# Paced gathers, a sixth table looked up on TensorE, and halves added by GpSimd, in a recommendation tower

**Profile.** One profiled execution on the slowest core, in us unless ns is written; L12 is line 12 of the kernel. 1 busy time (PEld: TensorE's weight loads), 2 busy tenths in 40 slices (PEclk: granted clock), 3 DMA queues, 4 the chain that ended last, 5 costly groups with the idle time before them and its releaser, 6 DMA issues.

```text
span 186.4 us, 3161 instructions
## 1 busy us (share of the span) xinstructions
PE 158.2 (85%) x1200; PEld 88.7 (48%) x1200; DVE 120.6 (65%) x329; ACT 79.9 (43%) x144; POOL 96.0 (51%) x106
## 2 busy tenths in 40 slices
PE   0189799988698998999944999899988999599995
PEld 0127125765583543444533564455534744366465
DVE  2699994669779999989996485528631881412100
ACT  2169998674404664663401324334432213121320
POOL 2620778700008777787777777777877774000000
PEclk9999955996859999999998799999999999999996
DMA  6999999999999389821111111111111111000000
GB/s 164 407 409 438 432 414 386 425 341 319 315 222 195 76 346 349 355 55 28 25 28 30 24 29 28 28 21 28 32 23 26 30 28 25 0 0 0 0 0 2
DMA packets 6878, 28.34 MB, mean 152 GB/s; under 512 B 2448, under 2 KB 2800, under 8 KB 5200
## 3 DMA queue, kind: packets, MB, share of 16 engines
q1 hardware_dynamic: 3024, 21.32, 28.7%
q0 software_dynamic: 3616, 6.36, 16.3%
q10 hardware_dynamic: 224, 0.47, 0.8%
HBM read 28.14 MB, written 0.01 MB: 151 GB/s over the span
## 4 chain that ended last, share of the span: by engine, by line
POOL 40%; PE 25%; issue 14%; DVE 8%; ACT 6%; DMA 4%; POOLq 1%; SPq 0%; DVEq 0%
POOL slots L348 15%; POOL rows L348 9%; POOL feat_rows L348 8%; POOL prods L348 8%; PE psL L767 6%; PE psD L744 5%; PE psH L828 5%; PE psL L840 4%; PE psH L818 4%; ACT area L407 4%; DMA q_sb<-in_qconst 3%; PE psD L748 2%; DMA slots<-in_big,ids_sb 1%; DVE prods L546 1%; ACT feat_rows L397 1%
## 5 line engine op out<-in xcount | busy, mean ns | idle before, releaser
L818 PE MATMUL psH<-mask_z,w_sb 128*128 128x512 f32 x128 | 61.3, 607 | 0.0
L348 POOL DMA_INDIRECT rows<-in_big,ids_sb x32 | 31.6, 989 | 40.3 <-PE psL L767 19.2
L348 POOL DMA_INDIRECT slots<-in_big,ids_sb x32 | 30.4, 949 | 9.8 <-issue 9.8
L818 PEld LDWEIGHTS psH<-mask_z,w_sb 128*128 128x128 f32 x128 | 23.8, 194 | 22.6 <-issue 18.9
L828 PE MATMUL psH<-lot,w_sb 128*128 128x512 f32 x64 | 29.1, 592 | 0.0
L672 DVE TENSOR_TENSOR lot<-psH,lot 128x512 f32<-128x512 f32 x16 | 11.1, 692 | 27.4 <-PE psH L818 27.2
L465 ACT ACTIVATE lot<-lot 128x512 f32<-128x512 f32 x16 | 10.1, 630 | 31.1 <-DVE lot L672 31.1
L744 PE MATMUL psD<-featAT,hotc_sb 96*128 96x512 bf16 x44 | 19.6, 533 | 3.6 <-ACT lot L407 1.5
L563 DVE TENSOR_REDUCE msums<-slots 128x49 f32<-128x3136 f32 x6 | 20.4, 3411 | 0.0
L434 ACT ACTIVATE mask_z<-psZ 128x512 f32<-128x512 f32 x16 | 9.5, 595 | 25.2 <-PE psZ L795 25.2
L579 DVE SCALAR_TENSOR_TENSOR psL<-q_sb,lom,psL 128x98 f32<-128x98 f32 x80 | 19.9, 321 | 0.0
(11 more groups left out here) (71 smaller groups left out, 278.9 us busy)
## 6 DMA issues: line engine op xcount, KB each, us to landing
slots<-in_mid SPq DMA_DIRECT2D x8, 1568.0 KB, 23.0
lot<-in_small SPq DMA_DIRECT2D x4, 1568.0 KB, 13.2
slots<-in_mid POOLq DMA_DIRECT2D x2, 1568.0 KB, 23.8
w_sb<-in_w SPq DMA_DIRECT2D x1, 1024.0 KB
rows<-in_big,ids_sb POOLq DMA_INDIRECT x32, 5.8
w_sb<-in_w SPq DMA_DIRECT2D x1, 512.0 KB, 23.5
slots<-in_big,ids_sb POOLq DMA_INDIRECT x32, 2.5
hotc_sb<-in_hotc ACTq DMA_DIRECT2D x1, 384.0 KB, 4.9
```

Of the source, the lines that this page charges most:

```text
L348: pool.indirect_dma_start(out=rows[:, f, t, :] if f < NFIRST else rows_last[t // GT][:, f - NFIRST, t % GT, :], out_offset=None, in_=big[f ...
L818: last = t_.matmul(psH[:, n % 2, :], w1_sb[:, k0 + c, m * P:(m + 1) * P], zT[:, u % 2, c, :], start=(c == 0), stop=(c == KE - 1))
```

**Starting point.**

| what | value |
|---|---|
| time, median of 3 runs | 189.07 us (188.9 to 189.64) |
| profiled execution: its time, its span | 188.22 us, 186.4 us |
| TensorE matmul busy | 158.2 us (85%) |
| VectorE busy | 120.6 us (65%) |
| GpSimd busy | 96.0 us (51%) |
| ScalarE busy | 79.9 us (43%) |
| mean granted clock of TensorE | 0.927 |
| 96 gathers, about 0.95 us of GpSimd each (page, 4 lines) | 92 us |

**Reference program.**

```python
e = jnp.stack([tbl_0[ids[:, 0]], ..., tbl_31[ids[:, 31]]], axis=1)   # (2048, 32, 64)
s = jnp.sum(e, axis=-1)
z = s[:, ROW] * s[:, COL]                                            # 496 pairs
h = jnp.concatenate([z, dense_ctx], axis=1)                          # 496 + 16
h = jnp.maximum(h @ W_top1 + b_top1, 0.0)                            # 512 -> 512
h = jnp.maximum(h @ W_top2 + b_top2, 0.0)                            # 512 -> 256
y = h @ W_top3
```

**Change tried.** A sixth middle table is loaded and looked up, and five tables instead of six are gathered (80 gathers). Gathers go out four at a time, one field of one group, each four behind a count of finished distance matmuls or finished dense steps of TensorE. For tables 0 and 1 both halves are loaded into slots of their own, and GpSimd adds the second to the first with a tensor_tensor; the slots are dealt anew, and later loads wait for these additions. `mid_take` writes its unread product to a bf16 buffer in SBUF instead of back to PSUM. Two buffers are shared (`mrest` lies over `wide` and `wrest`).

```diff
-NMID = 5
+NMID = 6
 NFIRST = 2
-HOT_RING = 10
+HOT_RING = 12
-SLOTS_OF = ((0,), (1,), (2, 3), (4, 0), (1, 2))
+SLOTS_OF = ((0,), (2,), (4, 1), (3, 0), (2, 4), (1, 3))
+HALF_OF = (1, 3)
...
 def late_hot(g, m):
     j = HOT_RING + g * NMID + m
-    return [j] if g < GROUPS - 2 else []
+    return [] if g >= GROUPS - 2 else [j] if m < MT1 else [j, j + 1]
-TAKES_BESIDE = ((0, 1), (2, 3), (4,), ())
+TAKES_BESIDE = ((0, 1), (2, 3), (4, 5), ())
...
             for k in ADDED:
                 sp.dma_start(slots[:, SLOTS_OF[k][0], :], mids[k][:, 0, :]).then_inc(d_mid[k][0], 16)
+                sp.dma_start(slots[:, HALF_OF[k], :], mids[k][:, 1, :]).then_inc(d_half[k], 16)
...
+            sp.wait_ge(featT_done, len(FEAT_BANKS))
             mid_half(2, 0)
+            sp.wait_ge(halves_added, 1)
             mid_half(2, 1)
-            sp.wait_ge(featT_done, len(FEAT_BANKS))
+            sp.wait_ge(halves_added, 2)
             mid_half(3, 0)
-            sp.wait_ge(mid_summed, pieces(0) + 1)
-            mid_half(3, 1)
-            sp.wait_ge(mid_summed, pieces(1) + 1)
-            mid_half(4, 0)
-            sp.wait_ge(mid_summed, pieces(2) + 1)
-            mid_half(4, 1)
+            places = [(3, 1)] + [(k, i) for k in range(4, NMID) for i in (0, 1)]
+            for n, (k, i) in enumerate(places):
+                sp.wait_ge(mid_summed, n + 1)
+                mid_half(k, i)
...
             def add_half_rows(k):
                 pool.wait_ge(d_mid[k][0], 16)
-                pool.dma_start(slots[:, SLOTS_OF[k][0], :], mids[k][:, 1, :], accum_op=ALU.add,
-                               max_dma_last_dim=2 * SLOT).then_inc(d_added[k], 16)
-            def first_rows(g, t0, t1):
-                for t in range(g * GT + t0, g * GT + t1):
-                    for f in range(NFIRST):
-                        gather(f, t)
-            first_rows(0, 0, 2)
+                pool.wait_ge(d_half[k], 16)
+                x, y = slots[:, SLOTS_OF[k][0], :], slots[:, HALF_OF[k], :]
+                pool.tensor_tensor(x, x, y, ALU.add).then_inc(halves_added, 1)
+            def four(f, g):
+                for t in range(g * GT, (g + 1) * GT):
+                    gather(f, t)
+            four(0, 0)
             pool.wait_ge(featT_done, len(FEAT_BANKS))
-            first_rows(0, 2, GT)
-            first_rows(1, 0, GT)
+            four(1, 0)
+            pool.wait_ge(dist_done, 24)
+            four(0, 1)
+            pool.wait_ge(dist_done, 33)
+            four(1, 1)
             for k in ADDED:
                 add_half_rows(k)
             pool.wait_ge(picked, SMALL_PICKS)
-            first_rows(2, 0, GT)
-            first_rows(3, 0, GT)
+            step = 0
+            for g in (2, 3):
+                for f in range(NFIRST):
+                    if step:
+                        pool.wait_ge(h_done, step)
+                    four(f, g)
+                    step += 2
             for g in range(GROUPS):
...
                     pool.wait_ge(mid_summed, pieces(NMID))
+                    step = l1_done(GROUPS - 1) + 1
                 for f in range(NFIRST, NBIG):
-                    for t in range(g * GT, (g + 1) * GT):
-                        gather(f, t)
+                    pool.wait_ge(h_done, step if g >= 2 else min(step, l1_done(GROUPS - 1)))
+                    four(f, g)
+                    step += 2
...
                 if k in ADDED:
-                    dve.wait_ge(d_added[k], 16)
+                    dve.wait_ge(halves_added, k + 1)
...
                 dve.wait_ge(picked, n + 1)
+                dve.wait_ge(taken, n - 1)
                 for t in range(GT):
                     tile = g * GT + t
-                    x = psL[:, n % 2, t * QM:(t + 1) * QM]
-                    last = v.scalar_tensor_tensor(out=x, in0=iota, scalar=lom[:, tile, k:k + 1], in1=x,
+                    last = v.scalar_tensor_tensor(out=unread[:, n % 2, t, :], in0=iota, scalar=lom[:, tile, k:k + 1],
+                                                  in1=psL[:, n % 2, t * QM:(t + 1) * QM],
                                                   op0=ALU.is_equal, op1=ALU.mult,
                                                   accum_out=s[:, tile, MID0 + k:MID0 + k + 1])
...
             mid_sum(3, 1)
-            mid_sum(4, 0)
-            mid_sum(4, 1)
+            for k in range(4, NMID):
+                for i in (0, 1):
+                    mid_sum(k, i)
```

More of the change, by code:

```diff
@@ L47 @@
 LAST0 = MID0 + NMID
-assert (NSMALL, NBIG, MID0, LAST0, FIELDS) == (21, 6, 23, 28, 32)
+assert (NSMALL, NBIG, MID0, LAST0, FIELDS) == (21, 5, 23, 29, 32)
 HALF = P // 2
@@ L206, in dlrm_tower @@
         sums = sb("sums", [P, SROWS], F32)
-        wide = sb("wide", [P, SCOLS_PAD], F32)
-        wrest = sb("wrest", [P, SCOLS_PAD], F32)
+        both = sb("both", [P, 2 * SCOLS_PAD], F32)
+        wide, wrest = both[:, 0:SCOLS_PAD], both[:, SCOLS_PAD:2 * SCOLS_PAD]
         wlast = sb("wlast", [P, SCOLS_PAD], BF16)
         msums = sb("msums", [P, NMID, QM], F32)
-        mrest = sb("mrest", [P, NMID, QM], F32)
+        mrest = both[:, 0:NMID * QM].rearrange("p (k q) -> p k q", k=NMID)
+        assert NMID * QM <= 2 * SCOLS_PAD
         mlast = sb("mlast", [P, NMID, QM], BF16)
@@ L245, in dlrm_tower @@
         assert n_h2 + (GROUPS - 2) * n_last <= NSLOT * SLOT
+        unread = sb("unread", [P, 2, GT, QM], BF16)
         s = sb("s", [P, TILES, FIELDS], F32)
@@ L266, in dlrm_tower @@
         d_mid = [[sem(f"d_mid{k}_{i}") for i in range(len(SLOTS_OF[k]))] for k in range(NMID)]
-        d_added = {k: sem(f"d_added{k}") for k in ADDED}
+        d_half = {k: sem(f"d_half{k}") for k in ADDED}
+        halves_added = sem("halves_added")
         d_w1 = sem("d_w1")
```

**Forecast.** VectorE's in-order list was taken to bound the middle of the span, TensorE's late layers waiting behind it. +8.2 - 4.6 + 2.0 = +5.6 us, less about 0.8, on 189.07 gave about 193.9 us, range 190.5 to 197.

**Effect.** The kernel now needs 6.1% more time.

The kernel takes 200.81 us (median of 9 runs, 199.75 to 201.79) where it took 189.14 us in the runs beside it: a ratio of 1.0606, 95% interval 1.0579 to 1.0633. It is 11.7 us slower; the forecast was 4.8 us slower. The profiled execution has a span of 198.2 us (186.4 before).

What follows compares the result with a forecast made beforehand.

Steps and rivals of the forecast that it cites:

- nothing comes off its list there: VectorE's middle sums: tables 0 and 1, halves added by GpSimd, are still summed once by VectorE; no saving counted.
- The sixth table's price on VectorE's list: Before group 0's products: two half sums, 6.74 us, and two splits, about 0.5 us; with one take, about 8.2 us later.
- The waits of the late transposes for gathers: TensorE's late transposes: waits of 0.75, 1.52 and 2.30 us should go with 16 gathers fewer, gaining 4.6 us.
- Late takes and indicator matmuls: Groups 1 to 3: sixth takes, partly hidden, cost 1.6 us and two more indicator matmuls 0.4 us; together +2.0 us.
- 8.2 - 4.6 + 2.0 = 5.6 us: Whole kernel: delay before group 0's products, less removed gather waits, plus later takes and matmuls; net loss 5.6 us.
- The takes to a bf16 buffer: VectorE's takes: writing bf16 to SBUF, not f32 to PSUM, may shorten them; about 0.8 us taken off.
- The six takes of group 0: VectorE in group 0: five takes lasted 5.07 us before; the sixth adds one more at 1.0 us.

**Why the prediction was too low.**

**The main cause.** The forecast was 193.9 us, the kernel took 200.81. The change costs 11.7 us, and two things make it up: VectorE is held some 5 us behind GpSimd's additions, which the forecast did not have, and the sixth table costs some 6 us net, which it had nearly right. With the accumulating loads put back alone, the kernel took 194.7 us; with five tables again alone, 194.25 us; with both, 189.0 us, the time before the change (ratio 0.9993, 0.9957 to 1.0029). With the loads put back alone, two executions out of five still took 199 us: in the one that was profiled the hold was gone, but VectorE waited 4.43 us for gathered rows instead.

**The step that failed.** The prediction said of the two tables whose halves GpSimd adds that VectorE sums them once as before, "so nothing comes off its list there", and priced the additions at nothing. That nothing comes off is right. That nothing comes on, as the price of nothing has it, is wrong: the additions run from 34.65 to 48.28 us, and VectorE, which comes to a copy of the dense inputs at 43.06 us, ends that copy, which took 0.23 us before the change, only at 48.37 us. All its sums behind it, and TensorE's picks and early layers, start about 5 us later. With one addition only, ending at 44.44 us, the copy ended at 44.53 us, and the time was 196.3 us. With the accumulating loads the copy took 0.23 us again. When the copy was written as a reduction, the reduction took 0.29 us and the three products behind it 6.51 us instead of 1.53: the hold passed to the next instruction with two inputs in SBUF, and nothing was won. VectorE's reductions (0.99 and 0.88 us) and its products with one input in PSUM (0.55 us) ran beside the additions at their usual length.

The Trainium skill says this in SBUF — State Buffer, section Who interferes with whom: VectorE and GpSimd share a pair of ports under an exclusive lock; a copy in a 2-port mode, or an instruction with two SBUF inputs against a GpSimd instruction that reads SBUF, waits for the whole instruction of the other, and a `tensor_reduce` does not contend. The traces agree, as far as they go: copy 5.31 us, products 6.51 us, reduction 0.29 us; in which mode the copy ran, no run here shows. Reading the diff for such pairs would have given the place of the missing term: the timeline before has the copy of the dense inputs at 43.22 us and the products behind it at 43.36 us, and GpSimd's loads, whose place the additions took, at 34 us. Its size hangs on the length of an addition, 6.8 us, which no run before the change shows.

**What was right.** The sixth table's price on VectorE's list: two half sums and two splits were put at about 7.2 us and came to 7.24 us (98.64 to 105.88 us). The waits of the late transposes for gathers, 0.75, 1.52 and 2.30 us, went away whole, as forecast (4.6 us). Late takes and indicator matmuls were put at 2.0 us; from the first late addition of group 0 to that of group 3 the kernel gained 2.4 us, which leaves 2.1 us for them; 0.8 us of these come from a lower clock in group 0 (3.77 us between its first two late additions, 3.00 before), so that the agreement of this term is in part luck. So this part of the sum, 8.2 - 4.6 + 2.0 = 5.6 us, came out near the 6 us or so that taking the sixth table out gave back.

**Terms that were mis-sized.** The takes to a bf16 buffer were credited with 0.8 us; their products follow each other after 0.24 us as before, and gain nothing. The six takes of group 0 last 6.7 us, not 6.1: TensorE had sat idle for 8.23 us behind VectorE's longer list, its granted clock was 0.65 in that stretch and 0.52 in the next 4.5 us, and its picks, mostly at the lower of the two levels (1.2 GHz), left VectorE gaps of 0.37 and 0.34 us. With matmuls that filled the idle stretch the clock there was 1.00 and the takes lasted 5.9 us. The late stage's first step of layer 1 took 3.62 us instead of 3.11, at a granted clock of 0.50, the lower level; four such matmuls later on take 1.88 us at 1.00. The idle stretch is not needed for this: with five tables again TensorE waited 1.00 us there instead of 8.23, and the step took 3.62 us too.

**Where the gain of the fewer gathers went.** It was there, 4.6 us, but at the wrong end: gathers held TensorE for 4.6 us at the late transposes, while VectorE's middle sums held it in the middle of the span, and the change moved work from the first list to the second, at 7.24 us and more for a table.

**What to carry to other kernels.**

Work given to an engine that seems idle is not free if it holds the engine that sets the pace, as GpSimd's additions held VectorE's copy for 5.1 us here: look up what VectorE does in the stretch in which GpSimd will read SBUF, and price a copy or a product of two tensors of SBUF there at the time to the end of GpSimd's instruction. Such a hold shows in a trace as one instruction many times its usual length, counted as busy and not as idle, which ends together with one of the other engine. And moving work from a waiting engine to the one that the middle of the span waits for costs its full length there, plus what the engine behind loses of its clock (0.9 us in the takes here). And where one wait is taken away, another may stand right behind it, as the wait of 4.43 us for gathered rows did in one execution.

**What was not expected of the hardware.**

- The hold lasted to the end of GpSimd's instruction each time: 48.37 against 48.28 us, and 44.53 against 44.44 us with one addition.
- GpSimd's addition of two tensors of 3136 f32 per partition took 6.8 us (13.63 us for two; 7.39 us in the run with one addition); VectorE's reduction over one such tensor takes 3.41 us.
- The product's output to a bf16 buffer in SBUF instead of f32 in PSUM did not shorten the pitch of the takes: 0.24 us for 98 elements in both traces.
- The late stage's first step of layer 1, the same four matmuls, took 3.62 us with an idle stretch of 8.23 us ahead of the takes, with that stretch filled by other matmuls, and with five tables and no such stretch; in one execution it took 2.79 us.
